# A graph layer with a 4-nearest-neighbour search: nine instead of eleven column blocks of pass 2 inside the search, and a later normalisation

### What does this kernel compute?

```python
# x: 8192 x 128, adj: 8192 x 8192 (float32), W's 128 x 128
# layer 0
A = a * adj + (1 - a) * I
x = layernorm(x + relu((A @ x) / A.sum(1)[:, None] @ W0.T + b0))
# layer 1
def lap_mul(A, x):
    d = 1 / sqrt(A.sum(-1))
    return d[:, None] * (A @ (d[:, None] * x))
z = leaky_relu(lap_mul(adj, x) @ W1 + b1, 0.1)
d2 = |z_i|^2 + |z_j|^2 - 2 z z^T
S = exp(-sqrt(max(d2, 0) + 1e-10) / 2)     # of each row only the 4 largest are kept
out = lap_mul(S + adj, x) @ W2 + b2
x = layernorm(x + out)
```

### Which lines change?

`EARLY` loses two column blocks (9 and 10) and `LATE` gains them: 288 instead of 352 early steps, 14 instead of 10 steps per row block in the last stage. 28 instead of 20 of the early steps stand in the tail behind the search. In the epilogue of the last stage VectorE instead of GpSimd adds EPS to the variance, and the last four operations of a block's normalisation stand 14 steps behind the block's end, in the block after the next boundary, instead of 8 or 9. The loads and splits of the late columns are moved to match.

```diff
--- before.py
+++ after.py
@@ -47,8 +47,8 @@
     chunks = [(0, b, c) for b in range(NB) for c in order0(b)]
     chunks += [(1, b, c) for b in PO for c in range(b, NB)]
     CH1 = len(chunks)
-    EARLY = [[0], [1, 2], [3, 4], [5, 6, 7], [8, 9, 10]]
-    LATE = list(range(11, NB))
+    EARLY = [[0], [1, 2], [3, 4], [5, 6, 7], [8]]
+    LATE = list(range(9, NB))
     chunks += [(3 + n, b, c) for n, cols in enumerate(EARLY) for b in range(NB) for c in cols]
     CHE = len(chunks)
     chunks += [(2, b, c) for b in range(NB) for c in LATE]
@@ -72,7 +72,7 @@
                for b in range(1, NB)}
 
 
-    E0, E1, E2 = 28, 6, 18
+    E0, E1, E2 = 28, 6, 19
     START0 = {b: last[0, b] + 1 for b in range(NB)}
     START1, at = {}, 0
     for b in PO:
@@ -80,10 +80,10 @@
         START1[b] = at
     START2 = {b: last[2, b] + 1 for b in range(NB)}
     AT0 = [0, 0, 1, 1, 2, 2, 3, 4, 5, 6, 7, 8, 9, 9, 10, 10, 11, 11, 12, 12, 15, 15, 16, 16, 18, 18, 19, 19]
-    AT2 = [2, 2, 3, 3, 4, 4, 5, 5, 5, 5, 6, 6, 6, 6, 8, 8, 9, 9]
-
-
-    FROM, SECOND, G_SECOND, TAIL = 7 * JC, 14 * JC + 5, G1 + 2 * NB, 20
+    AT2 = [2, 2, 3, 3, 4, 4, 5, 5, 6, 6, 7, 7, 8, 8, 9, 14, 14, 14, 14]
+
+
+    FROM, SECOND, G_SECOND, TAIL = 7 * JC, 14 * JC + 5, G1 + 2 * NB, 28
     early_at = {}
     for g in range(G1, GE - TAIL):
         at = (FROM + (g - G1) * (SECOND - FROM) // (G_SECOND - G1) if g < G_SECOND else
@@ -372,7 +372,7 @@
             save_v3_tile(NT - 3)
             load_x1_tile(NT - 1)
 
-            PARTS = [(44, 48), (48, 52), (52, 60), (60, NT)]
+            PARTS = [(36, 40), (40, 48), (48, 60), (60, NT)]
 
             def load_v3(n):
                 lo, hi = PARTS[n]
@@ -419,7 +419,7 @@
                         load_part2(b + 1)
                     if START2[b] == 2 * k:
                         load_res(b + 1)
-                    if START2[b] + 10 == 2 * k:
+                    if START2[b] + 16 == 2 * k:
                         save_out(b)
             save_out(NB - 2)
             save_out(NB - 1)
@@ -547,6 +547,10 @@
             for s in range(2):
                 pool.wait_ge(v3_out[s], 16 * (NT // 2))
 
+            def find_rstd2(b):
+                pool.wait_ge(ep2, E2 * b + 15)
+                nc.gpsimd.tensor_tensor(rstd, var4, minus_half, ALU.pow).then_inc(rstd_done, 1)
+
             def gather(n):
                 wait(pool, term_done, NB + n // TI - 1 if n >= GOTS else 0)
                 for k in range(K):
@@ -559,10 +563,10 @@
                     if b == 0 and t == 2:
                         add_part(len(RUNS) - 1)
                     if b > 1 and t == 3:
-                        find_rstd(ep2, E2 * (b - 2) + 14, NB + b - 2)
+                        find_rstd2(b - 2)
                     gather(b * TI + t)
-            find_rstd(ep2, E2 * (NB - 2) + 14, 2 * NB - 2)
-            find_rstd(ep2, E2 * (NB - 1) + 14, 2 * NB - 1)
+            find_rstd2(NB - 2)
+            find_rstd2(NB - 1)
 
         @block.scalar
         def _(act):
@@ -724,7 +728,7 @@
 
             def split_v2(n):
                 c = LATE[n]
-                act.wait_ge(v3n_in[[0, 1, 2, 2, 3][n]], 16)
+                act.wait_ge(v3n_in[[0, 1, 1, 2, 2, 2, 3][n]], 16)
                 nc.scalar.activation(v_hi[:, c * TI:(c + 1) * TI, :], sc[0][:, c * TI:(c + 1) * TI, :],
                                      ACT.Copy).then_inc(v2hi_done, 1)
 
@@ -741,15 +745,15 @@
                 if n == 8:
                     weight(NT - 1)
                     scale_x1(NT - 1)
-                if n >= 16:
-                    split_v2(n - 16)
+                if n >= 22:
+                    split_v2(n - 22)
             for g in range(GE, G2):
                 if g + 2 < G2:
                     evac_hi(g + 2)
                 if g == GE:
                     save_ue(len(RUNS) - 1)
-                if g == GE + 2:
-                    split_v2(4)
+                if g == GE + 4:
+                    split_v2(6)
 
         @block.vector
         def _(dve):
@@ -895,8 +899,17 @@
                 elif n == 5:
                     dve.wait_ge(ep2, base + 5)
                     nc.vector.tensor_tensor(y2, y2, res[b % 2], ALU.add).then_inc(ep2, 1)
+                elif n < 14:
+                    norm(ep2, base, n, 6, None, y2)
+                elif n == 14:
+                    dve.wait_ge(ep2, base + 14)
+                    wait(dve, rstd_done, NB + b)
+                    nc.vector.tensor_scalar(var4, aggr[:, :, 1], EPS, None, ALU.add).then_inc(ep2, 1)
                 else:
-                    norm(ep2, base, n, 6, NB + b + 1, y2)
+                    t = n - 15
+                    dve.wait_ge(rstd_done, NB + b + 1)
+                    nc.vector.tensor_scalar(y2[:, t, :], y2[:, t, :], aggr[:, t, 0:1], rstd[:, t:t + 1],
+                                            ALU.subtract, ALU.mult).then_inc(ep2, 1)
 
             def weighted(n):
                 dve.wait_ge(got_in[n % GOTS], 16 * K * (n // GOTS + 1))
@@ -952,14 +965,14 @@
                 if g + 2 < G2:
                     evac_lo(g + 2)
                 if g < GE:
-                    if g - tail[0] >= 16:
-                        split_v2(g - tail[0] - 16)
+                    if g - tail[0] >= 22:
+                        split_v2(g - tail[0] - 22)
                     continue
-                if g == GE + 2:
-                    split_v2(4)
+                if g == GE + 4:
+                    split_v2(6)
                 b = (g - GE) // (2 * len(LATE))
                 for t in range(TI):
-                    if first[2, b] + 1 + 2 * t == g:
+                    if first[2, b] + 1 + 3 * t == g:
                         weighted(b * TI + t)
                 for b in range(NB - 1):
                     if START2[b] == g:
@@ -967,6 +980,9 @@
                     for n in range(E2):
                         if START2[b] + AT2[n] == g:
                             epilogue2(b, n)
+            for n in range(E2):
+                if START2[NB - 2] + AT2[n] >= G2:
+                    epilogue2(NB - 2, n)
             add_part(NB - 1)
             for n in range(E2):
                 epilogue2(NB - 1, n)
```

### What does the profiler show before the change?

The page is one execution under the profiler, slowest core; times in us unless marked ns, Lnnn a source line. Parts: engine busy times, 40 slices in busy tenths (PEclk is TensorE's granted clock), DMA queues, the critical chain, the costliest instruction groups (busy, mean ns, idle before and its releaser), DMA issues.

```text
span 3998.8 us, 50211 instructions
## 1 busy us (share of the span) xinstructions
PE 3752.4 (94%) x18498; PEld 3070.1 (77%) x18498; DVE 2887.4 (72%) x2322; ACT 2495.0 (62%) x2899; POOL 2072.9 (52%) x1503
## 2 busy tenths in 40 slices
PE   6889999999999999999998999999999999967887
PEld 5677788888888888777767888888888888846665
DVE  5776777666666655788869987777777777756766
ACT  5666666666665555677765676776666666643343
POOL 3444444444333333100001568888888887868886
PEclk9999999999999999999999999999999999988888
DMA  9999999999999999898970345555544444467776
GB/s 334 357 375 357 376 362 367 351 343 343 328 330 323 311 303 301 314 335 328 344 276 6 136 149 179 179 180 178 175 170 163 169 174 164 169 239 260 271 269 205
DMA packets 359315, 1049.01 MB, mean 262 GB/s; under 512 B 29184, under 2 KB 81792, under 8 KB 308896
## 3 DMA queue, kind: packets, MB, share of 16 engines
q1 hardware_dynamic: 277152, 760.55, 57.0%
q10 hardware_dynamic: 73728, 268.47, 17.0%
q0 software_dynamic: 8192, 16.79, 1.3%
HBM read 739.71 MB, written 305.99 MB: 262 GB/s over the span
## 4 chain that ended last, share of the span: by engine, by line
PE 67%; DMA 10%; POOL 9%; DVE 6%; issue 4%; ACT 3%; SPq 0%; POOLq 0%; DVEq 0%; ACTq 0%
PE t_ps L989 10%; PE acc L1003 9%; PE acc L1005 9%; PE acc L1004 9%; POOL sc L553 8%; PE t_ps L1108 5%; PE t_ps L1101 5%; PE t_ps L1103 5%; PE t_ps L1102 5%; DMA a_nat<-in_adj_dram 4%; DMA a_nat<-at_scratch 3%; DVE a_lo L760 3%; PE x_ps L1013 3%; PE x_ps L1011 3%; PE x_ps L1012 3%
## 5 line engine op out<-in xcount | busy, mean ns | idle before, releaser
L579 ACT ACTIVATE a_hi<-a_nat 128x1024 fp32r<-128x1024 f32 x784 | 827.8, 1060 | 508.1 <-PE acc L1005 404.0
L442 POOL TENSOR_TENSOR fold<-a_nat 128x1024 f32<-128x1024 f32 x256 | 617.1, 2410 | 977.9 <-DVE rparts L766 954.1
L760 DVE TENSOR_TENSOR a_lo<-t_ps,a_hi 128x1024 fp32r<-128x1024 f32 x512 | 624.9, 1222 | 547.9 <-ACT a_hi L579 547.5
L504 POOL TENSOR_TENSOR a_lo<-a_nat,a_hi 128x1024 fp32r<-128x1024 f32 x342 | 821.9, 2405 | 246.4 <-ACT a_hi L579 246.0
L1003 PE MATMUL acc<-a_hi,v_hi 128*128 128x512 f32 x1888 | 816.7, 433 | 101.6 <-DVE a_lo L760 95.5
L585 ACT ACTIVATE a_t<-t_ps 128x1024 f32<-128x1024 f32 x512 | 526.0, 1027 | 580.3 <-PE t_ps L989 406.6
L945 DVE MAX8 rparts<-sc 128x8 f32<-128x8192 f32 x64 | 556.4, 8693 | 311.1 <-ACT sc L696 311.1
L1005 PE MATMUL acc<-a_lo,v_hi 128*128 128x512 f32 x1888 | 754.6, 400 | 0.0
L1004 PE MATMUL acc<-a_hi,v_lo 128*128 128x512 f32 x1888 | 750.3, 397 | 0.0
L696 ACT ACTIVATE sc<-t_ps 128x1024 f32<-128x1024 f32 x512 | 525.5, 1028 | 341.6 <-PE t_ps L1108 320.2
L760 DVE TENSOR_TENSOR a_lo<-a_nat,a_hi 128x1024 fp32r<-128x1024 f32 x442 | 535.8, 1220 | 123.7 <-ACT a_hi L579 118.6
(11 more groups left out here) (107 smaller groups left out, 4705.8 us busy)
## 6 DMA issues: line engine op xcount, KB each, us to landing
a_nat<-at_scratch SPq DMA_DIRECT2D x392, 1024.0 KB, 4.9
a_nat<-in_adj_dram SPq DMA_DIRECT2D x256, 1024.0 KB, 9.7
at_scratch<-a_t ACTq DMA_DIRECT2D x512, 512.0 KB, 7.0
u_scratch<-u_sb SPq DMA_DIRECT2D x95, 256.0 KB, 2.3
y<-u_scratch SPq DMA_DIRECT2D x64, 256.0 KB, 2.7
term<-in_x_dram SPq DMA_DIRECT2D x16, 256.0 KB, 10.6
x_scratch<-y SPq DMA_DIRECT2D x16, 256.0 KB, 9.5
term<-x_scratch SPq DMA_DIRECT2D x64, 64.0 KB, 1.8
```

Of the source, the lines that this page charges most:

```text
L442: nc.gpsimd.tensor_tensor(fold[k % 2][:, :, :], a_nat[k % SLOTS][:, :, 0:IB // 2], a_nat[k % SLOTS][:, :, IB // 2:IB], ALU.add).then_inc(f ...
L504: nc.gpsimd.tensor_tensor(a_lo[split_of[g]][:, :, :], a_nat[g // 2 % SLOTS][:, 2 * (g % 2):2 * (g % 2) + 2, :], a_hi[split_of[g]][:, :, :] ...
L579: nc.scalar.activation(a_hi[split_of[g]][:, :, :], src, ACT.Copy).then_inc(hi_done, 1)
L760: nc.vector.tensor_tensor(a_lo[split_of[g]][:, :, :], src, a_hi[split_of[g]][:, :, :], ALU.subtract).then_inc(lo_done, 1)
```

### How fast was the old version?

| | before |
|---|---|
| time, median (lowest to highest) | 3994.98 us (3992.04 to 4004.82) |
| profiled execution: its time, its span | 4000.56 us, 3998.8 us |
| TensorE busy | 3752.4 us (94%) |
| VectorE busy | 2887.4 us (72%) |
| ScalarE busy | 2495.0 us (62%) |
| GpSimd busy | 2072.9 us (52%) |
| DMA | 1049 MB, mean 262 GB/s |
| shares of the chain that ended last | PE 67%, DMA 10%, POOL 9%, DVE 6%, issue 4%, ACT 3% |

### Faster or slower?

New time over old: 0.9921, so faster.

The kernel after takes 3965.94 us (median of four runs, 3964.79 to 3966.25) against 3996.43 us of the kernel before, timed alongside: a ratio of 0.9921, 95% interval 0.9904 to 0.9938. That is 30 us less, where 69 us less was forecast, and it lies just above the end of the forecast's range, 3965 us.

The account below looks back on a forecast made before the run. TensorE was taken to bound the search and GpSimd's gathers the last stage before the change; -99 us in the search plus 30 us in the last stage made -69 us, about 3926 us, range 3890 to 3965.

Parts of the forecast that it names:

- 99 us saved: Search: 72 early steps leave it, each costing about 1.37 us of TensorE, which sets the time there; 99 us saved.
- 30 given back: Last stage: 16 row blocks each 1.9 us longer from four more steps per block, so 30 us lost.
- the step that failed: Tail behind the search: eight added steps lie beside the wait for the last search result and cost the end nothing.
- a term that was too small: Last stage: a row block goes from 26.1 to 28 us because three resources near 25 to 26 us won't mesh perfectly.
- The single sums: Last stage, per block: TensorE 24.4 us at full clock, DMA 26.0 us, GpSimd near 25.6 us.
- off the chain: Last stage: the later rstd removes part of VectorE's 72.1 us wait for GpSimd, which was taken not to set the time.
- The other side: Last stage: full DMA queues lengthen gathers and chunk loads, block over 32.5 us, 104 us lost, 4000 us or more; slower: chance 0.03.

### Why the forecast had the sign right and more than twice the gain

**The main cause.** The kernel became faster because TensorE, which is busy without a gap in the search, does 72 steps less there: from the first to the last row tile's scale the search took 1399.9 us before and 1306.4 after, 93.5 us less. Of these, 66 us came back: 24.4 us in the tail behind the search, 5.2 us in the first block of the last stage and 37.0 us in the fifteen others. The forecast had 99 us saved and 30 given back. Its distance from the profiled spans (34.7 us less instead of 69) is 24.4 us in the tail, 12.2 in the last stage and 5.5 in the search, less 7.6 us by which the unchanged code before the search happened to be shorter in this execution; that last part is chance.

**The search.** The forecast took 72 steps at 1.37 us, 99 us, from the spacing of the matmuls. TensorE's work on the scores, from the first to the last matmul that completes a piece of them, became 98.0 us shorter (1406.7 us before, 1308.7 after), so the step holds. By the scales it is 93.5 us, because the last tile's scale comes later behind TensorE's last score, 36.5 us instead of 31.8: there the tail has already begun.

**The tail, the step that failed.** The forecast had the eight steps added to the tail lie beside the wait for the last search result and cost nothing. From the last scale to the first gather it took 27.8 us before and 52.2 us after (59.6 and 88.7 us from TensorE's last score). Two things were missed. First, GpSimd's list has the additions of the tail's partial sums ahead of the first gather, and SyncE's list the tail's transfers ahead of the store of the last tile; so the gathers can't start before the tail is done, and its length counts in full. With eight steps less in the tail (both forms with two columns in the last group) it was 13.7 us shorter. Second, taking columns 9 and 10 out of the group 8, 9, 10 left a group of one column, so that each run (the steps of a group in one row block) has two steps in the tail instead of six, and each run pays a trip: partial sum loaded from DRAM (2.7 to 3.4 us), added by GpSimd (1.3 us, some 1.8), stored. The trace has such a run about every 5 us, with the chain through the load and the addition. With the columns grouped 5,6 and 7,8 instead (as many steps and runs in the whole kernel, but four steps to a run in the tail), the chain went back to the splits and products and the stretch fell by 8.2 us to 44.0. With both the grouping and the shorter tail it was 30.3 us, near the 27.8 us of before: of the 24.4 us, 8.2 are the two-step runs, 13.7 the eight steps, and 2.5 are left (12.1, 12.1 and 4.9 of 29.1, counted from TensorE's last score). The Trainium skill, page "DMA: Bandwidth & Descriptors", section "Anatomy of one DMA — SWDGE (gpsimd) path", gives a DMA a fixed part of about 2.0 us plus its bytes at 436 GB/s, and so 2.6 us for these 256 KB as an estimate by that page; the section is written for GpSimd's path, and these loads from SyncE's queue, 2.7 us at the shortest in the chain, agree with it. The stores of the same size from that queue landed in 2.0 us in the median over the kernel, less than the estimate.

**The last stage, a term that was too small.** The forecast gave a block 28 us, 1.9 us more than before, and 30 us in all; measured were 28.65 us, 2.46 more, and 42 us with the first block. Two other versions with the same last stage took 28.21 and 28.41 us a block, so up to 0.4 of the 0.65 us over 28 lies within the scatter of single executions. The single sums were close: TensorE was busy 262.4 of 300 us, 25.1 us a block (24.4 forecast), the DMA share 0.92 is 26.4 us (26.0), and GpSimd's gathers and its power need 27.1 us a block (226.7 + 50.9 us for 171 gathers, 16 to a block, and 12.2 us for 11 powers) where 25.6 were forecast, since a gather lengthened from 1243 to 1326 ns. What the sums don't show is the waiting at each boundary. With the four operations of the normalisation put one step later, TensorE's wait for the block's sum fell from 15.3 to 4.0 us in 11 boundaries and a block to 27.65 us. With half of four chunks' loads left out of each block, so that it loads the bytes of before, a block took 27.73 us, with both 27.30 us. So each is worth at most about 1 us alone and 1.35 us together, and 1.1 us of the 2.46 is left that no run here separates. A second guess, made after the result, that the chunk loads set the block, was wrong for their bytes: 2 MB less per block brought 0.9 us and not the 2 us and more that I expected. That the trip of a load through three chunk buffers sets it stays untested; with both changes a fifth of the chain was still chunk loads.

**The later normalisation, also misjudged.** The forecast called the wait that it removes off the chain. With the normalisation put back to its old place and form, and all else as after, the kernel took 0.9966 of the time of before (0.9949 to 0.9982) instead of 0.9921 (0.9904 to 0.9938), and a block 29.66 us: it is worth 1.0 us a block or more. The cause of that is open. In that version VectorE waited 18.3 us for GpSimd in 300 us, but the chain that ended last there was gathers for 71%, a gather took 1421 ns instead of 1326, and GpSimd's list filled 300 of the 300 us; so GpSimd's longer list is as good an explanation as VectorE's wait, and no run separates the two.

**The other side.** The forecast's way to a slower kernel was a block over 32.5 us by full DMA queues. The share did reach 0.92, the loads landed in 7.3 us instead of 6.2, and a block stayed below 29 us.

### What carries over to other kernels?

Work moved out of a full stage is saved there at the price of that stage, but its cost at the new place is that of the chain there: follow every engine's list from the stage's end to the first instruction of the next, since a step that runs "beside" a wait delays whatever stands behind it in those lists. When the columns of a group change, look at what is paid per group: here a group of one column instead of three tripled the trips per step. And undo by itself a part of the change that was judged to be off the chain: here such a part carried more than half of the gain. Look, too, at what stands ahead of a sum that another engine waits for: the operations that this part moved stood there, and one step later they cost up to 1 us a block less.

### What was not expected of the hardware?

- The first row tile's scale, behind passes 0 and 1 and code that is the same in all versions, came between 2118.0 and 2132.4 us in the eight profiled executions. Differences of 10 us in total time are therefore read better from a stage's own events than from two totals, and a stage's own scatter (28.21 to 28.65 us for a block of the same code) is read beside them.
- TensorE's mean granted clock in 300 us of the last stage was 0.89 of 2.4 GHz before the change, with TensorE busy 245 us, and 0.99 after it, busy 262 us: by the mean of 0.99 the added steps ran almost wholly at the upper level.
- GpSimd's gathers, the same 256, took 314.6 us in all before and 332.5 us after with 2 MB more of chunk loads per block; with those loads cut, 330.3 us, as in the two versions that regroup the early columns (331.2 and 330.6). So it isn't the bytes of the chunk loads that lengthen them. The two engines' timelines show a long gather only beside VectorE's work: before (3640 to 3940 us), the 40 gathers during which VectorE did nothing took 0.95 us at most, and the 40 of 1.5 us or more had VectorE busy for 96% of their time; after (3600 to 3900 us), it is 8 gathers of 0.96 us at most, and 39 with 92%. That VectorE's work is the cause is not shown, since many gathers beside it are short too.
